# A graph-attention kernel on eight cores: seven direct sums for fourteen, a fourth bank for early h, matmuls of ones in TensorE's idle stretches

## The chip, the cores and the metric

The program runs on all 8 cores of one Trainium2 chip. Each core does the same work on its own 1024 of the 8192 rows; no core waits for another. The metric is the device time in microseconds (us) of the slowest core. Below, PE is TensorE, DVE is VectorE, ACT is ScalarE, POOL is GpSimd and SP is SyncE.

## What is computed

One layer of graph attention over a dense 8192 x 8192 adjacency, with a residual and a layer norm:

```python
h = input @ W                                   # 8192 x 128
e = leaky_relu((h @ a_src)[:, None] + (h @ a_dst)[None, :], negative_slope=0.2)
valid = (adj > 0) & (h.sum(axis=1) != 0)[None, :]
att = where(valid, softmax(where(valid, e, NEG), axis=1), 0.0)
L = valid.sum(axis=1)
attention = where(att >= 1e-4, att, 0.0) * L[:, None]      # and 0 where the row's top is not above 1e-4
y = x + elu(h + attention @ h)
out = (y - mean(y)) / sqrt(var(y) + 1e-5)
```

## The kernel before

A core's 1024 rows are cut into chunks of 384, 384 and 256 columns (c = 0, 1, 2), and the 8192 neighbours into 64 tiles of 128 (j = 0 to 63); "tile (c, j)" is a 128 x 384 or 128 x 256 block of the transposed attention matrix. The exponential of the leaky relu is factored, so that no exponential is taken per element. Each tile goes through these steps:

- a mask of 0 and 1 from the adjacency, made on DVE (`masks`, L763) or, for four units of four tiles in chunk 0 (`ACT_MASKED`), on ACT (L705). POOL issues the loads (L498), each behind a wait until PE is done with the unit that held the place before.
- the weights q, on DVE (`weights`, L866, one instruction a tile) or, for tiles 19, 31, 43 and 55 of chunk 0 (`POOLED`), on POOL (L554 and L558);
- `branches` on ACT (L658): which side of the relu each element is on;
- `row_stats` on PE: narrow matmuls that sum mask and branch into a bank of row sums (three of 4 columns, L1241, and three of 7 columns, L1249). For the tiles in `DIRECT` (chunk 0, every second tile from 26 to 52) there is no branch on ACT: PE sums q itself by one 1 x 384 matmul in f32 (L1256). After the last one, ACT copies the summed row (`direct_row`, L717, at tile 59) and PE turns it into the row sums by three matmuls (`direct_turned`, L1266, ahead of tile 62);
- when all 64 tiles of a chunk are summed, a chain of small steps makes the threshold of each row: `row_sums` on DVE (L884 to L889), `threshold` on POOL (L575 to L589), `odd_tau` on DVE (L895, L898), `tau_to_all` on PE (L1282), `tau_copy` on ACT (L666);
- `kept`, which sets the elements under the threshold to 0: on DVE (L877), or by `over` on ACT (L697) and a product on POOL (L545);
- `products` on PE: 128 x 128 by 128 x 384 in f32, two records each (L1296), into the output.

While PE multiplies tile (c, j), the other engines make the weights and branches of chunk c + 1, eight to ten tiles ahead of it (`LEAD`). PE takes the row sums of four of these tiles ahead of every four products.

Before the first tile, `h_group` on PE (L1165) makes the first three of 16 groups of h = x W, four tiles each, into three banks of PSUM (`h_ps`, `NHB` = 3); the other thirteen stand between the row sums of chunk 0, after every third tile. ACT copies each group out (`h_copy`, L613), and POOL scales it. Ahead of the first groups stands a transpose of `d_least` (L1216); DVE reads it in `too_spread` (L833, after its tile 8), which sets a flag for a fallback path.

The order on each engine is the order of the code: one program per engine, joined by semaphores. At the very start PE runs nine matmuls of ones that nobody reads (`keep_busy`, L1143).

Of the kernel before, what the change touches and what calls it, by code (L numbers as in the profile page):

```python
# [6 lines left out]
P = 128  # L7
# [6 lines left out]
def factored_attention(nc, flag, xT, x_own, adjT, W_a, out):  # L14
# [53 lines left out]
    OUT_AT = 3  # L68
    WARM = (7, 1, 1)


    DIRECT = tuple(range(26, 54, 2))
    DIRECT_COPY_AT, DIRECT_TURN_AT = 59, 62
# [7 lines left out]
    MASK_LEAD = 2  # L81
    GATE_AT = 40
    ACT_MASKED = (9, 11, 13, 14)
# [4 lines left out]
    NH = NT // HB  # L88
    QUADS = 4
    NQ = NH // QUADS  # L90
    LAST_ROW = NX * XC - XC
    BY_COLUMNS = XC // P
    ROWS = 32 * (QUADS - 1) + 3
    NHB = 3
    ALPHA, THR, EPS = 0.2, 1e-4, 1e-5
# [10 lines left out]
    with ctx:  # L106
# [13 lines left out]
        Wa = sb("Wa", [P, 3])  # L120
# [55 lines left out]
        o_ps = bank("o_ps")  # L176
        h_ps = [acc_ps[0], acc_ps[1], o_ps]
        s_ps, k_ps = rho_ps, tau_ps[0]
# [424 lines left out]
        def _(act):  # L603
# [13 lines left out]
            for g in range(NQ):  # L617
                act.wait_ge(rows_done, g + 1)
                nc.scalar.copy(sd_rows[:, g * 512:(g + 1) * 512], h_ps[g % NHB][0:ROWS, :])\
                  .then_inc(rows_copied, 1)  # L620
# [138 lines left out]
        def _(dve):  # L759
# [6 lines left out]

            for bank in h_ps:
                nc.vector.memset(bank[:, :], 0.0).then_inc(banks_zeroed, 1)
# [216 lines left out]
            for c in range(NC):  # L985
                for j in range(NT):
# [12 lines left out]
                    if c + 1 < NC and j == ODD_AFTER[c + 1]:  # L999
                        odd_tau(c + 1)  # L1000
                    if j == GATE_AT:
                        row_gate(c)
# [135 lines left out]
        def _(pe):  # L1138
            def keep_busy(times):

                ones = ones_col[:, :].broadcast_to([P, P])
                for _ in range(times):
                    nc.tensor.matmul(rho_ps[0][:, 0:P], ones, ones, start=True, stop=True)  # L1143

            pe.wait_ge(ones_ready, 1)
            keep_busy(WARM[0])

            pe.wait_ge(consts_ready, 3)
            pe.wait_ge(weights_loaded, 16)
            nc.tensor.transpose(k_ps[:, 0:P], W_sb[:, :], ident[:, :]).then_inc(WT_done, 1)  # L1150
            keep_busy(WARM[1])
            pe.wait_ge(WT_copied, 1)
            nc.tensor.matmul(k_ps[:, P:P + 3], WT_sb[:, :], a3[:, :], start=True, stop=True)\
              .then_inc(Wa_done, 1)
            keep_busy(WARM[2])
            pe.wait_ge(Wa_copied, 1)

            def h_group(g):
                if g >= NHB:
                    pe.wait_ge(h_copied, g + 1 - NHB)  # L1160
                else:
# [21 lines left out]

            pe.wait_ge(banks_zeroed, NHB)
            for g in range(NQ):
                if g >= NHB:
                    pe.wait_ge(rows_copied, g + 1 - NHB)
                for q in range(QUADS):
                    b = QUADS * g + q
                    if b * 512 >= LAST_ROW:  # L1190
                        break
                    if b * 512 % XC == 0:
                        pe.wait_ge(x_loaded[b * 512 // XC], 16)
                    last = nc.tensor.matmul(h_ps[g % NHB][32 * q:32 * q + 3, :], Wa[:, :],  # L1194
                                            xT_sb[:, b * 512:(b + 1) * 512], start=True, stop=True)
# [17 lines left out]
            spread_s(NRC[0], 4)  # L1213
            pe.wait_ge(least_ready, 1)
            pe.wait_ge(K_ready, 2)
            nc.tensor.transpose(k_ps[0:1, 0:P], d_least[:, :], ident[:, :]).then_inc(least_turned, 1)  # L1216

            def row_stats(c, j):
# [16 lines left out]
                if j == 0 and c == 1:  # L1235
                    pe.wait_ge(cols_copied, NQ + 1)
                if j == 0 and c == 2:
# [70 lines left out]
            for g in range(NHB):  # L1308
                h_group(g)
            for j in range(NT):  # L1310
                if j == DIRECT_TURN_AT:
                    direct_turned()
                row_stats(0, j)
                if j % 3 == 2 and NHB + j // 3 < NH:
                    h_group(NHB + j // 3)
            pe.wait_ge(h_copied, NH)
            summed = NT
            for c in range(NC):
                for j in range(NT):

                    if j % GROUP == 0:
                        due = weights_until(c, j - 1)
                        for g in range(summed, due):
                            row_stats(g // NT, g % NT)
                            if g == NT + TAU_AFTER - 1:
                                tau_to_all(0)
                        summed = due
                    if c + 1 < NC and j == TAU_AT[c]:
                        tau_to_all(c + 1)
                    products(c, j)  # L1330
                    if c and j == OUT_AT + 2:
                        turn_out(c - 1)
# [110 lines left out]
```

## Time and profile before

| | us |
|---|---|
| median of 3 runs (lowest to highest) | 226.29 (225.16 to 228.49) |
| the profiled execution's own time | 224.3 |
| its span, slowest core (core 3) | 222.4 |
| spans of the 8 cores | 221.1 to 222.4 |

The 1.9 us between the profiled execution's time and its span lie around the span. The granted clock of a row is a share of 2.4 GHz: 1.00 is 2.4 GHz and 0.50 is 1.2 GHz. In a timeline row the first number is the start, the second the time from the first start to the last end of the instructions merged in the row, and the bracket the idle time of the engine ahead of it with what ended it.

### The profile page before, as it was taken

Reading aid. Unit: us, or ns where it says so; the run is one execution under the profiler, and the core shown is the slowest. Engines: PE = TensorE matmul, PEld = TensorE weight load, DVE = VectorE, ACT = ScalarE, POOL = GpSimd, SP = SyncE. Lnnn points to the kernel's source line nnn. Section 1 sums busy time; section 2 is a strip of 40 time slices with the busy share of each in tenths; the row PEclk is TensorE's granted clock in tenths of the full one; section 3 lists DMA queues with packets and bytes.
Section 4 is the critical chain, followed back from the end, with each engine's and each line's share of the span. In section 5 each row is a group of like instructions: output and inputs, shape, how many; then the busy total and the mean of one; then the engine's idle time right before and its main releaser. Section 6 shows DMA issues by size and latency. Waiting matters only on the chain.

```text
span 222.4 us, 4638 instructions; the slowest of 8 cores (221.1 to 222.4 us)
## 1 busy us (share of the span) xinstructions
PE 197.2 (89%) x1635; PEld 132.1 (59%) x1635; DVE 182.4 (82%) x422; ACT 161.1 (72%) x326; POOL 137.8 (62%) x199
## 2 busy tenths in 40 slices
PE   8577939989997599999999999999999999999950
PEld 7015839856536446656566655666565657888830
DVE  2011999999992899999999499999999568999933
ACT  3121699999968889999999979999969917821010
POOL 2034397999751478888988876976938867920000
PEclk9999788999997559999999999999999999999995
DMA  6999999999699967755855414566600003000011
GB/s 139 323 281 191 157 153 154 144 140 154 88 146 146 153 115 126 126 85 96 141 97 94 83 24 88 94 97 94 97 1 1 0 4 94 1 0 3 35 41 32
DMA packets 6511, 22.47 MB, mean 101 GB/s; under 512 B 720, under 2 KB 1232, under 8 KB 6480
## 3 DMA queue, kind: packets, MB, share of 16 engines
q0 software_dynamic: 4608, 16.78, 48.9%
q1 hardware_dynamic: 1872, 5.31, 7.9%
q8 instruction: 15, 0.25, 0.5%
q14 instruction: 16, 0.13, 0.2%
HBM read 38.34 MB, written 0.52 MB: 175 GB/s over the span
## 4 chain that ended last, share of the span: by engine, by line
PE 64%; DVE 15%; DMA 6%; ACT 6%; POOL 3%; issue 3%; SPq 2%; DVEq 0%; ACTq 0%
PE acc_ps L1296 47%; DVE q_sb L866 8%; DMA q_sb<-in_xT 6%; PE stat_ps L1241 5%; PE tau_ps L1256 4%; PE stat_ps L1249 4%; DVE mask L763 3%; ACT branch L658 3%; POOL q_sb L545 3%; SPq L454 2%; PE acc_ps L1165 1%; ACT above L697 1%; DVE q_sb L877 1%; PE tau_ps L1203 1%; PE stat_ps L1266 1%
## 5 line engine op out<-in xcount | busy, mean ns | idle before, releaser
L1296 PE MATMUL acc_ps<-q_sb,hD 128*128 128x384 f32 (+1 forms) x384 | 123.4, 468 | 0.9 <-POOL q_sb L545 0.8
L658 ACT ACTIVATE branch<-q_sb,b_steep 128x384 bf16<-128x384 f32 (+1 forms) x178 | 94.5, 574 | 9.3 <-DVE q_sb L866 7.0
L545 POOL TENSOR_TENSOR q_sb<-q_sb,above 128x384 f32<-128x384 f32 (+1 forms) x94 | 83.7, 908 | 21.2 <-ACT above L697 19.4
L866 DVE SCALAR_TENSOR_TENSOR q_sb<-rho_ps,b_col,mask 128x384 f32<-128x384 f32 (+1 forms) x188 | 96.0, 560 | 0.1
L1296 PEld LDWEIGHTS acc_ps<-q_sb,hD 128*128 128x128 f32 x384 | 70.2, 192 | 34.3 <-POOL q_sb L545 9.5
L697 ACT ACTIVATE above<-tau_row,E_steep 128x384 bf16<-128x384 f32 (+1 forms) x94 | 54.6, 592 | 1.1 <-POOL q_sb L545 0.2
L1241 PEld LDWEIGHTS stat_ps<-mask_parts,mask 128*128 128x128 bf16 x512 | 29.0, 97 | 30.1 <-ACT branch L658 15.9
L1241 PE MATMUL stat_ps<-mask_parts,mask 128*128 128x4 bf16 (+1 forms) x512 | 32.1, 167 | 9.8 <-ACT branch L658 5.2
L877 DVE SCALAR_TENSOR_TENSOR q_sb<-tau_ps,E_even,q_sb 128x256 f32<-128x256 f32 (+1 forms) x70 | 32.9, 514 | 2.1 <-ACT tau_row L666 2.1
L498 POOL DMA_DIRECT2D mask<-in_adjT x32 | 20.0, 634 | 21.4 <-DMA q_sb<-in_xT 13.0
L1249 PE MATMUL stat_ps<-branch_parts,branch 128*128 128x7 bf16 x470 | 29.2, 167 | 0.0
L763 DVE TENSOR_SCALAR mask<-mask 128x1536 bf16<-128x1536 bf16 (+2 forms) x28 | 27.0, 965 | 0.1
L1249 PEld LDWEIGHTS stat_ps<-branch_parts,branch 128*128 128x128 bf16 x470 | 23.6, 96 | 0.0
L877 DVE SCALAR_TENSOR_TENSOR q_sb<-rho_ps,E_even,q_sb 128x384 f32<-128x384 f32 x28 | 16.6, 607 | 0.0
L536 POOL TENSOR_TENSOR hD<-hD,D_sb 128x512 f32<-128x512 f32 x14 | 15.3, 1108 | 0.2
L1165 PE MATMUL acc_ps<-W_a_sb,q_sb 128*128 128x128 f32 x88 | 14.2, 314 | 0.0
L1165 PEld LDWEIGHTS acc_ps<-W_a_sb,q_sb 128*128 128x128 f32 x88 | 12.5, 222 | 1.4 <-issue 1.3
L777 DVE COPY cols<-stat_ps 128x12 f32<-128x12 f32 x8 | 0.8, 162 | 13.3 <-PE stat_ps L1180 13.3
L1256 PE MATMUL tau_ps<-q_sb,D_sb 128*1 128x384 f32 x28 | 11.3, 484 | 0.0
L673 ACT COPY oT<-acc_ps 128x384 f32<-128x384 f32 (+1 forms) x3 | 1.3, 437 | 11.1 <-PE acc_ps L1296 11.1
L1194 PE MATMUL acc_ps<-q_sb,Wa 128*3 128x512 f32 x20 | 5.1, 592 | 3.9 <-DMA q_sb<-in_xT 3.8
L884 DVE TENSOR_REDUCE sums<-stat_ps 128x3 f32<-128x9 f32 (+1 forms) x3 | 0.5, 167 | 9.7 <-PE stat_ps L1249 9.7
(130 smaller groups left out, 120.3 us busy)
## 6 DMA issues: line engine op xcount, KB each, us to landing
mask<-in_adjT POOLq DMA_DIRECT2D x16, 384.0 KB, 8.0
mask<-in_adjT POOLq DMA_DIRECT2D x8, 768.0 KB, 7.4
q_sb<-in_xT SPq DMA_DIRECT2D x8, 512.0 KB, 9.3
mask<-in_adjT POOLq DMA_DIRECT2D x8, 512.0 KB, 5.7
q_sb<-in_x_own SPq DMA_DIRECT2D x1, 512.0 KB, 3.7
out_dram<-q_sb SPq DMA_DIRECT2D x2, 192.0 KB, 2.1
out_dram<-q_sb SPq DMA_DIRECT2D x1, 128.0 KB, 2.6
W_a_sb<-in_W_a SPq DMA_DIRECT2D x1, 65.0 KB, 2.3
```

Of the source, the lines that this page charges most:

```text
L498: pool.dma_start(mask_unit(n), adjT[c][n - UNIT0[c]]).then_inc(adj_loaded[slot(n)], 16)
L545: nc.gpsimd.tensor_tensor(place, place, above[:, m % NB, 0:WIDTHS[c]], ALU.mult)\
L658: nc.scalar.activation(branch[:, n % NV, 0:WIDTHS[c]], weights_of(c, j)[0], ACT.Sigmoid, bias=b_steep[:, j:j + 1], scale=STEEP).then_inc(b ...
L697: nc.scalar.activation(above[:, m % NB, 0:WIDTHS[c]], tau_row[:, c % 2, 0:WIDTHS[c]], ACT.Sigmoid, bias=E_steep[:, j:j + 1], scale=-STEEPER)\
L763: nc.vector.tensor_scalar(mask_unit(n), mask_unit(n), 0.0, None, ALU.is_gt)\
L866: nc.vector.scalar_tensor_tensor(out=place, in0=rho_ps[c % 2][:, 0:WIDTHS[c]], scalar=b_col[:, j:j + 1], in1=mask_of(c, j), op0=ALU.max, o ...
L877: nc.vector.scalar_tensor_tensor(out=place, in0=tau_ps[c % 2][:, 0:WIDTHS[c]], scalar=E_even[:, j:j + 1], in1=place, op0=ALU.is_le, op1=AL ...
L1165: last = nc.tensor.matmul(h_ps[g % NHB][:, t * F:(t + 1) * F], xT_sb[:, j * P:(j + 1) * P], W_sb[:, :], start=True, stop=True)
L1241: last = nc.tensor.matmul(stat[:, SK * i + 3:SK * i + (4 if direct else 7)], m[:, i * P:(i + 1) * P], mask_parts[:, j, 3:4 if direct else ...
L1249: last = nc.tensor.matmul(stat[:, SK * i:SK * i + 7], branch[:, at, i * P:(i + 1) * P], branch_parts[:, j, :], start=False, stop=(j == NT ...
L1256: last_direct = nc.tensor.matmul(k_ps[0:1, 0:WIDTHS[0]], D_sb[:, j, :], weights_of(c, j)[0], start=(j == DIRECT[0]), stop=(j == DIRECT[-1]))
L1296: nc.tensor.matmul(acc_ps[c % 2][:, 0:WIDTHS[c]], hD[:, j, :], weights_of(c, j)[0], start=(j == 0), stop=(j == NT - 1)).then_inc(mm_done, 1)
```

## The change

- `DIRECT` holds every fourth tile from 26 to 50: seven tiles in place of fourteen. The other seven get a branch on ACT and six narrow matmuls on PE like any tile.
- `NHB` is 4: the second bank of row sums, free until chunk 1, takes the fourth h group, so that four groups stand ahead of the first tile and twelve between the tiles. (The first stage of the kernel, which used the same three banks, keeps them as `rows_ps`.) PE's first row sum of chunk 1 waits until all of h is copied.
- Ten matmuls of ones stand behind the four h groups (`WARM_START`), and the transpose of `d_least` behind them.
- One matmul of ones stands ahead of the row sums of each of the tiles 57 to 63 of chunk 0, one ahead of each of the tiles 0 to 7 of chunk 1, and three ahead of the first product.
- `row_gate` (two small instructions on DVE) stands at tile 62 of chunk 1's loop and at tile 30 of chunk 2's, where it stood at tile 40 in all three.

```diff
+    WARM_START = 10
+    WARM_TILES, WARM_LEAD, WARM_LAST = 1, 1, 3
+    WARM_FROM = 57
-    DIRECT = tuple(range(26, 54, 2))
+    DIRECT = tuple(range(26, 54, 4))
-    GATE_AT = 40
+    GATE_AT = (40, 62, 30)
-    NHB = 3
+    NRB, NHB = 3, 4
...
-        h_ps = [acc_ps[0], acc_ps[1], o_ps]
+        h_ps = [acc_ps[0], acc_ps[1], o_ps, stat_ps[1]]
+        rows_ps = h_ps[:NRB]
...
-                    if j == GATE_AT:
+                    if j == GATE_AT[c]:
                         row_gate(c)
...
-            def keep_busy(times):
+            def keep_busy(bank, times):
                 ones = ones_col[:, :].broadcast_to([P, P])
                 for _ in range(times):
-                    nc.tensor.matmul(rho_ps[0][:, 0:P], ones, ones, start=True, stop=True)
+                    nc.tensor.matmul(bank[:, P:2 * P], ones, ones, start=True, stop=True)
...
-            pe.wait_ge(least_ready, 1)
-            pe.wait_ge(K_ready, 2)
-            nc.tensor.transpose(k_ps[0:1, 0:P], d_least[:, :], ident[:, :]).then_inc(least_turned, 1)
...
                 if j == 0 and c == 1:
-                    pe.wait_ge(cols_copied, NQ + 1)
+                    pe.wait_ge(h_copied, NH)
...
             for g in range(NHB):
                 h_group(g)
+            pe.wait_ge(K_ready, 2)
+            keep_busy(k_ps, WARM_START)
+            pe.wait_ge(least_ready, 1)
+            nc.tensor.transpose(k_ps[0:1, 0:P], d_least[:, :], ident[:, :]).then_inc(least_turned, 1)
             for j in range(NT):
+                if j >= WARM_FROM:
+                    pe.wait_ge(h_copied, NH)
+                    keep_busy(o_ps, WARM_TILES)
                 if j == DIRECT_TURN_AT:
                     direct_turned()
                 row_stats(0, j)
...
                         for g in range(summed, due):
+                            if c == 0 and j == 0:
+                                keep_busy(o_ps, WARM_LEAD)
                             row_stats(g // NT, g % NT)
...
                         summed = due
+                        if c == 0 and j == 0:
+                            keep_busy(o_ps, WARM_LAST)
```

On PE, from the spreading of the source terms (`cols`) to the first tile, the order before was this (L1165 is an h group, L1241 the first tile):

```order
L1173 MATMUL rho_ps<-ident,cols 128x128 x4
L1216 MATMUL tau_ps<-ident,d_least 1x128
L1165 MATMUL acc_ps<-W_a_sb,q_sb 128x128 x8
L1165 MATMUL o_ps<-W_a_sb,q_sb 128x128 x4
L1241 MATMUL stat_ps<-mask_parts,mask 128x4 x3
```

In the same place of the changed kernel, whose lines are four higher here (L1147 is a matmul of ones, L1313 the transpose of `d_least`):

```order
L1177 MATMUL rho_ps<-ident,cols 128x128 x4
L1169 MATMUL acc_ps<-W_a_sb,q_sb 128x128 x8
L1169 MATMUL o_ps<-W_a_sb,q_sb 128x128 x4
L1169 MATMUL stat_ps<-W_a_sb,q_sb 128x128 x4
L1147 MATMUL tau_ps<-ones_col 128x128 x10
L1313 MATMUL tau_ps<-ident,d_least 1x128
L1241 MATMUL stat_ps<-mask_parts,mask 128x4 x3
```

One h group, four matmuls, has come ahead of the first tile, and the transpose that DVE waits for now stands behind fourteen more matmuls.

On PE, at tiles 61, 62 and 63 of chunk 0 (a pair of L1241 and L1249 is a tile, L1266 is `direct_turned`), before:

```order
L1241 MATMUL stat_ps<-mask_parts,mask 128x4 x3
L1249 MATMUL stat_ps<-branch_parts,branch 128x7 x3
L1266 MATMUL stat_ps<-ones_col,direct_row 128x1 x3
L1241 MATMUL stat_ps<-mask_parts,mask 128x4 x3
L1249 MATMUL stat_ps<-branch_parts,branch 128x7 x3
L1241 MATMUL stat_ps<-mask_parts,mask 128x4 x3
L1249 MATMUL stat_ps<-branch_parts,branch 128x7 x3
```

and in the changed kernel:

```order
L1241 MATMUL stat_ps<-mask_parts,mask 128x4 x3
L1249 MATMUL stat_ps<-branch_parts,branch 128x7 x3
L1147 MATMUL o_ps<-ones_col 128x128
L1266 MATMUL stat_ps<-ones_col,direct_row 128x1 x3
L1241 MATMUL stat_ps<-mask_parts,mask 128x4 x3
L1249 MATMUL stat_ps<-branch_parts,branch 128x7 x3
L1147 MATMUL o_ps<-ones_col 128x128
L1241 MATMUL stat_ps<-mask_parts,mask 128x4 x3
L1249 MATMUL stat_ps<-branch_parts,branch 128x7 x3
```

Two matmuls of ones have come between tile 61 and the end of the row sums of chunk 0.

On ACT, from tile 28 to the mask that stands at tile 37, before (L613 copies an h group, L705 is a mask, L658 a branch):

```order
L613 COPY hD<-acc_ps 128x512
L705 ACTIVATE mask<-mask,edge_col 128x1536
L658 ACTIVATE branch<-q_sb,b_steep 128x384
L613 COPY hD<-acc_ps 128x512
L658 ACTIVATE branch<-q_sb,b_steep 128x384 x2
L613 COPY hD<-o_ps 128x512
L658 ACTIVATE branch<-q_sb,b_steep 128x384
L705 ACTIVATE mask<-mask,edge_col 128x1536
```

and in the changed kernel, with the lines four higher:

```order
L617 COPY hD<-acc_ps 128x512
L662 ACTIVATE branch<-q_sb,b_steep 128x384
L709 ACTIVATE mask<-mask,edge_col 128x1536
L662 ACTIVATE branch<-q_sb,b_steep 128x384
L617 COPY hD<-o_ps 128x512
L662 ACTIVATE branch<-q_sb,b_steep 128x384 x3
L617 COPY hD<-stat_ps 128x512
L662 ACTIVATE branch<-q_sb,b_steep 128x384 x2
L709 ACTIVATE mask<-mask,edge_col 128x1536
```

The branches of tiles 28, 32 and 36 are new there, three between the same copy and the same mask, and everything behind them on ACT stands that much later in its queue.

## Rows read from the trace of the kernel before

**Rows 1.** The page: PE's busy time, the granted clock in 40 slices, the chain by engine.
```profile
PE 197.2 (89%) x1635; PEld 132.1 (59%) x1635; DVE 182.4 (82%) x422; ACT 161.1 (72%) x326; POOL 137.8 (62%) x199
...
PEclk9999788999997559999999999999999999999995
...
PE 64%; DVE 15%; DMA 6%; ACT 6%; POOL 3%; issue 3%; SPq 2%; DVEq 0%; ACTq 0%
```
**Rows 2.** Timeline of ACT, core 3: tiles 27 to 63 of chunk 0, then chunk 1.
```profile
46.65 0.62 ACT L658 ACTIVATE branch<-q_sb,b_steep 128x384 bf16<-128x384 f32 x1 [0.49 <-DVE q_sb L866]
47.17 0.57 ACT L613 COPY hD<-acc_ps 128x512 f32<-128x512 f32 x1
47.64 1.57 ACT L705 ACTIVATE mask<-mask,edge_col 128x1536 bf16<-128x1536 bf16 x1
...
65.98 2.65 ACT L658 ACTIVATE branch<-q_sb,b_steep 128x384 bf16<-128x384 f32 x5 [2.20 <-POOL q_sb L558]
...
68.89 2.64 ACT L658 ACTIVATE branch<-q_sb,b_steep 128x384 bf16<-128x384 f32 x5
73.08 2.72 ACT L658 ACTIVATE branch<-q_sb,b_steep 128x384 bf16<-128x384 f32 x5 [1.55 <-DVE q_sb L866]
```
**Rows 3.** Timeline of PE, core 3: a direct sum, the turned row, tile 63.
```profile
65.52 0.81 PE L1256 MATMUL tau_ps<-q_sb,D_sb 128*1 128x384 f32 x2
...
70.32 1.44 PE L1266 MATMUL stat_ps<-ones_col,direct_row 1*128 1x1 f32 x6
...
71.87 0.22 PE L1241 MATMUL stat_ps<-mask_parts,mask 128*128 128x4 bf16 x3
```
**Rows 4.** Timeline of DVE, core 3: weights of tiles 46 to 57, then the first row sums.
```profile
57.06 5.86 DVE L866 SCALAR_TENSOR_TENSOR q_sb<-rho_ps,b_col,mask 128x384 f32<-128x384 f32 x11
...
72.21 0.17 DVE L884 TENSOR_REDUCE sums<-stat_ps 128x3 f32<-128x9 f32 x1 [3.97 <-PE stat_ps L1249]
...
72.44 2.71 DVE L866 SCALAR_TENSOR_TENSOR q_sb<-rho_ps,b_col,mask 128x384 f32<-128x384 f32 x5
```
**Rows 5.** Timeline of POOL, core 3: the load ahead of the weights of tile 55.
```profile
63.73 0.59 POOL L498 DMA_DIRECT2D mask<-in_adjT  x1 [1.51 <-PE stat_ps L1241]
```
**Rows 6.** Windows, core 3: busy of PE, PEld, DVE, ACT, POOL; clock; DMA share, GB/s.
```profile
46.00:66.00 20.00, 19.52 (x201) 10.18 (x197) 20.00 (x39) 17.25 (x28) 16.52 (x20) 1.00 0.90 137
66.00:69.00 3.00, 2.18 (x44) 1.44 (x42) 2.12 (x4) 3.00 (x7) 0.61 (x1) 1.00 0.96 117
69.00:72.00 3.00, 2.25 (x29) 2.14 (x30) 0.00 (x0) 2.53 (x5) 0.00 (x0) 0.61 1.08 164
...
77.00:83.00 6.00, 5.45 (x14) 2.62 (x15) 5.95 (x11) 5.32 (x11) 3.73 (x4) 0.50 0.73 124
```
**Rows 7.** Line L884: ns min/median/max, first and last start; core 0, then core 3.
```profile
L884 DVE TENSOR_REDUCE sums<-stat_ps x3: 164/168/170, 71.4 to 176.9; 128x3 f32<-128x9 f32 x2, 128x2 f32<-128x6 f32 x1
...
L884 DVE TENSOR_REDUCE sums<-stat_ps x3: 164/168/169, 72.2 to 177.8; 128x3 f32<-128x9 f32 x2, 128x2 f32<-128x6 f32 x1
```
**Rows 8.** Timeline of PE: the first four products; core 0, then core 3.
```profile
76.94 4.67 PE L1296 MATMUL acc_ps<-q_sb,hD 128*128 128x384 f32 x8
...
77.73 5.74 PE L1296 MATMUL acc_ps<-q_sb,hD 128*128 128x384 f32 x8
```
**Rows 9.** Timeline, core 3: ACT's last branches of chunk 1; PE's last row sum of it.
```profile
126.73 1.42 ACT L658 ACTIVATE branch<-q_sb,b_steep 128x384 bf16<-128x384 f32 x3
...
127.57 0.21 PE L1241 MATMUL stat_ps<-mask_parts,mask 128*128 128x4 bf16 x3
```
**Rows 10.** Timeline, core 3: PE from the third h group to the fourth; DVE's `too_spread`.
```profile
26.44 1.06 PE L1165 MATMUL o_ps<-W_a_sb,q_sb 128*128 128x128 f32 x8
31.47 0.21 PE L1241 MATMUL stat_ps<-mask_parts,mask 128*128 128x4 bf16 x3 [3.97 <-POOL branch_parts L442]
...
31.92 1.92 PE L1165 MATMUL acc_ps<-W_a_sb,q_sb 128*128 128x128 f32 x8
...
31.68 0.27 DVE L833 TENSOR_REDUCE span<-tau_ps 1x1 f32<-1x128 f32 x1
```

More of the change, by code:

```diff
@@ L618, in _ @@
                 act.wait_ge(rows_done, g + 1)
-                nc.scalar.copy(sd_rows[:, g * 512:(g + 1) * 512], h_ps[g % NHB][0:ROWS, :])\
+                nc.scalar.copy(sd_rows[:, g * 512:(g + 1) * 512], rows_ps[g % NRB][0:ROWS, :])\
                   .then_inc(rows_copied, 1)
@@ L764, in masks @@
                   .then_inc(mask_done, 1)
-            for bank in h_ps:
+            for bank in rows_ps:
                 nc.vector.memset(bank[:, :], 0.0).then_inc(banks_zeroed, 1)
@@ L1138, in _ @@
         def _(pe):
-            def keep_busy(times):
+            def keep_busy(bank, times):
                 ones = ones_col[:, :].broadcast_to([P, P])
                 for _ in range(times):
-                    nc.tensor.matmul(rho_ps[0][:, 0:P], ones, ones, start=True, stop=True)
+                    nc.tensor.matmul(bank[:, P:2 * P], ones, ones, start=True, stop=True)
             pe.wait_ge(ones_ready, 1)
-            keep_busy(WARM[0])
+            keep_busy(rho_ps[0], WARM[0])
             pe.wait_ge(consts_ready, 3)
@@ L1150, in _ @@
             nc.tensor.transpose(k_ps[:, 0:P], W_sb[:, :], ident[:, :]).then_inc(WT_done, 1)
-            keep_busy(WARM[1])
+            keep_busy(rho_ps[0], WARM[1])
             pe.wait_ge(WT_copied, 1)
@@ L1154, in _ @@
               .then_inc(Wa_done, 1)
-            keep_busy(WARM[2])
+            keep_busy(rho_ps[0], WARM[2])
             pe.wait_ge(Wa_copied, 1)
@@ L1182, in turn_rows @@
                 last.then_inc(cols_done, 1)
-            pe.wait_ge(banks_zeroed, NHB)
+            pe.wait_ge(banks_zeroed, NRB)
             for g in range(NQ):
-                if g >= NHB:
-                    pe.wait_ge(rows_copied, g + 1 - NHB)
+                if g >= NRB:
+                    pe.wait_ge(rows_copied, g + 1 - NRB)
                 for q in range(QUADS):
@@ L1193, in _ @@
                         pe.wait_ge(x_loaded[b * 512 // XC], 16)
-                    last = nc.tensor.matmul(h_ps[g % NHB][32 * q:32 * q + 3, :], Wa[:, :],
+                    last = nc.tensor.matmul(rows_ps[g % NRB][32 * q:32 * q + 3, :], Wa[:, :],
                                             xT_sb[:, b * 512:(b + 1) * 512], start=True, stop=True)
```

## The prediction, made before the changed kernel ran

> **What bounds the kernel now.** The page comes first: PE is busy for 89% of the span and carries 64% of the chain that ended last, and the granted clock falls in two places, the longer time in the thirteenth to fifteenth of the 40 slices, up to about 83 us [rows 1]. That reads as if PE decided everything and the lost clock were lost time. The timelines of the single engines say otherwise for the stretch that this change touches. From 47.17 on ACT runs its queue with hardly a gap: start to start a copy of h takes 0.47, a mask 1.48 (its 1.57 less the overlap with the next), a branch 0.51 [rows 2]. Between 47.17 and the branch of tile 55 at 65.98 stand seven copies, four masks and fourteen branches, 7 x 0.47 + 4 x 1.48 + 14 x 0.51 = 16.35 us of 18.81. ACT idled for 2.46 there, 2.20 of it in one wait for POOL's weights of tile 55 [rows 2]; POOL was late because the load ahead of them waited 1.51 for PE's row sums [rows 5]. So PE's fourteen direct sums (two records of a direct sum span 0.81 [rows 3], PE busy for 19.5 of 20 us [rows 6]) reach ACT by way of POOL. Behind tile 55 ACT has no gap until chunk 0 is done.
>
> The end of that stretch is the first row sum on DVE, at 72.21, after an idle time of 3.97 [rows 4]. What came last there was PE: the branch of tile 63, the fourth of the five that start at 68.89 [rows 2], ended at 71.03 (four times 0.51 and an overlap of 0.1), but PE spent 70.32 to 71.7 on the turned row, so that tile 63 started at 71.87 [rows 3], and 0.34 later DVE had its sum. From then on the chain is one of latencies: DVE's five weights from 72.44 to 75.06 [rows 4], the threshold, ACT, the first product at 77.73 [rows 8].
>
> Behind it, the span between the first row sums of chunks 0 and 2 is 105.5 on core 0 and 105.6 on core 3 [rows 7], although the first four products took 4.67 on core 0 and 5.74 on core 3 [rows 8]. A product that is 1 us slower changes nothing 100 us later, so PE isn't what decides in the loop of chunk 0. ACT is, by a little: of the three branches that start at 126.73 the first is the last of chunk 1 (0.51 and an overlap of 0.1: it ends at about 127.34), and PE's sum of that tile starts at 127.57 [rows 9]. If PE had been faster all through that loop, 0.2 us could have been won there.
>
> **The sum, part by part.** It is made against the profiled execution, 224.3 us (span 222.4 and 1.9 around it), which is 2.0 under the median of the runs shown, 226.29.
>
> *Seven more branches on ACT.* 7 x 0.51 = 3.57. PE loses seven direct sums there; each pair of records starts about 0.74 apart from the next work (0.81 less overlap) and six narrow matmuls take 0.16, so PE gets free by some 5 us, its row sums follow ACT at once, and POOL's load no longer waits past the point where ACT needs tile 55 (by the same steps ACT reaches it at 67.1, POOL has it at about 65.1). All of the 2.46 of idle time is filled: 3.57 - 2.46 = +1.11. The branch of tile 61 then ends at 71.1 and that of tile 63 at 72.14. DVE has its own new waits: the masks of tiles 52 and 56, which ACT makes, come at 61.2 and 64.6 by that sum, where DVE wants them at 60.2 (the seventh of the eleven weights from 57.06, 0.53 apart [rows 4]) and 62.8. That is 1.0 and 1.8, which the 3.97 of idle time behind the last weights covers; if masks came 1 us later still, DVE would be late for the first row sum as well.
>
> *Matmuls of ones at tiles 57 to 63.* A 128 x 128 matmul in f32 has two records; four of them take 1.06 at full clock [rows 10], so one costs 0.24, and 0.44 at half (1.92 for four in a row that lies nearly whole at half clock [rows 10]). In front of tiles 57 to 61 they hide in PE's waits for ACT while 0.24 + 0.16 is less than 0.51. At tiles 62 and 63 they don't: behind tile 61 (71.17 to 71.33) come one of ones, the turned row, tile 62, one of ones, tile 63. The turned row took 1.44 at half clock [rows 3, 6], 1.37 without its tail; at full clock I take half, 0.70. At full clock: 71.33 + 0.24 + 0.70 + 0.16 + 0.24 = 72.67, and 0.34 on, the first row sum at 73.0, +0.8 against 72.21. At half clock 0.44 + 0.16 is more than 0.51: PE falls behind from tile 57 on, starts tile 61 at 71.2, and ends with 71.4 + 0.44 + 1.37 + 0.16 + 0.44 + 0.34 = 74.15, +1.9.
>
> Which clock it is, the rows bound only. After 66 to 69, in which PE had narrow matmuls alone (2.18 busy of 3), the clock fell inside the next window [rows 6]. With seven direct sums fewer and no h group behind tile 35, the narrow stretch begins earlier, near 54, with one direct sum in some 3 us, and masks on ACT leave PE nothing to do for 1.5 at a time; the ones begin only at tile 57, near 68.4. So I expect half clock at the start of the ones and full clock before they end, and take +1.2 between +0.8 and +1.9. All of it goes on: ACT, DVE and POOL wait for this row sum.
>
> *Full clock at the first products.* They go from 5.74 to some 2.8, half of it: 2.9 us for PE. By the last branch of chunk 1 on ACT [rows 9] no more than 0.2 of it is kept. I take -0.2; the ends are 0 and -2.9. The Trainium skill ("TensorE: Matmul & The Clock Gate", part 1 on the HAM clock gate) says that TensorE's throttled state is its default and that activity lifts it, and on this the rows of the granted clock agree [rows 1, 6]. By that rule the ones return the whole 2.9 if PE decides, and the sum would be 224.3 + 0.8 - 2.9; by the two cores that differ in these products and not behind them [rows 7, 8], it is 224.3 + 1.2 - 0.2. I go by the cores.
>
> *The start.* PE waited 3.97 ahead of tile 0, for POOL [rows 10]. The fourth h group (1.0) and ten matmuls of ones (2.4) fill it from 27.5 to 30.9 and the transpose of `d_least` ends near 31.2, 0.5 before DVE reads it at 31.68 [rows 10]: no cost. The half clock that PE had at its next h group (1.92 for four, against 1.06) goes away, but ACT didn't wait for those groups, so nothing is won. If the ones ran at half clock, DVE would wait; that is a rival below.
>
> *Gates.* Two instructions on 128 x 3 numbers, nearest row 0.17 for one [rows 4], moved in DVE's queue where it waits later anyhow: 0, between -0.3 and +0.3. The wait for all of h at chunk 1 was met long before.
>
> Sum: 224.3 + 1.2 - 0.2 = 225.3, which is +1.0; on the median of the runs that is 227.3 us.
>
> **Rivals.**
>
> *PE decides after all (faster).* The chain of the page runs over PE's products [rows 1]; if PE kept its 2.9 us lead, with full clock at tiles 57 to 63, the time would be 226.29 + 0.8 - 2.9 = 224.2, or 223.4 if PE and not ACT had also set the row sum. Against it: ACT's gapless queue, and the two cores. Chance 0.20.
>
> *The clock falls all the same.* The ones come too late or too thinly; tiles 57 to 63 run at half clock, and the first products as before. The change then doesn't do what it says: +1.9, 228.2. For it: the clock stayed at half from 70 to 83 although PE was busy for 5.45 of 6 us from 77 on [rows 6]. Chance 0.20.
>
> *DVE waits for the transpose behind the ones (slower).* If the clock is at half when the ten of ones run, they and the h group take 10 x 0.44 + 1.8 = 6.2 from 27.5, the transpose ends near 34.0, and DVE stands 2.3 at 31.68. ACT follows DVE at tile 27 (it waited 0.49 there [rows 2]), so that all of it arrives: 226.29 + 1.0 + 2.3 = 229.6. It decides as soon as the transpose ends after 31.7. Against it: the clock was full before the wait, and nothing idles there now. Chance 0.10.
>
> **How the numbers follow.** The forecast of 227.3, with +0.6 to +1.7 on the median (226.9 to 228.0), has 0.45; the rivals 0.20, 0.20 and 0.10; 0.05 is left for what I don't see. The range has to take in the faster rival and the slower one: 223.5 to 229.7. Two per cent of the median is 4.5 us, about what a measurement of this kernel can tell from no change. No case here reaches 221.8 or 230.8 by its own sum; I give 0.04 for faster, 0.91 for the same and 0.05 for slower.
>
> **What would show it.** Right: ACT's wait ahead of tile 55 is gone, and its branches run on to about 72; the first row sum on DVE lies at 73.0 to 74.2; the first products take near 3 us and yet the distance from the first row sum of chunk 0 to that of chunk 2 stays at 105.3 to 105.6; DVE shows two new waits for ACT's masks, at 60 and 63; no idle time of PE over 1 us between 27.5 and 31. Wrong: a first row sum at or before 72.2; a distance under 104; a wait of DVE ahead of `too_spread`.

## The result, and the profile after

| | before | after |
|---|---|---|
| median of 4 runs each (lowest to highest), us | 226.05 (225.16 to 228.49) | 228.76 (227.56 to 230.57) |
| ratio, 95% interval | | 1.0179 (1.0132 to 1.0226) |
| profiled execution, us | 224.3 | 229.08 |
| its spans, 8 cores, us | 221.1 to 222.4 | 225.0 to 227.2 |

The changed kernel is slower: 0.0179 x 226.05 = 4.0 us, with 3.0 to 5.1 by the interval. The forecast was +1.0. The ratio is taken over the fast runs alone, without executions in which a die shows a lower granted clock, and so isn't the quotient of the two medians (2.7 us apart). Whether the change costs more than two per cent, for which the forecast gave 0.05, the interval leaves open.

The page after, again of core 3: busy times, the granted clock in 40 slices, the chain by engine and by line.

```profile
PE 205.6 (91%) x1698; PEld 143.3 (63%) x1698; DVE 186.1 (82%) x422; ACT 164.3 (72%) x333; POOL 137.8 (61%) x199
...
PEclk9678899679955558999999999999999999999996
...
PE 55%; DMA 11%; DVE 11%; ACT 9%; issue 6%; POOL 5%; SPq 1%; ACTq 0%; DVEq 0%
PE acc_ps L1296 42%; DMA mask<-in_adjT 6%; DVE q_sb L870 6%; ACT branch L662 5%; DMA q_sb<-in_xT 5%; PE o_ps L1147 4%; PE stat_ps L1241 4%; PE stat_ps L1249 4%; POOL q_sb L549 3%; DVE mask L767 3%; ACT above L701 2%; POOL mask L502 1%; SPq L458 1%; ACT mask L709 1%; DVE q_sb L881 1%
```

PE is busier than before [rows 1], and the matmuls of ones (L1147), meant for idle stretches, now hold 4% of the chain. The stretch of half clock is four slices long where it was three. The windows of core 3 show where it begins and ends (busy of PE, PEld, DVE, ACT, POOL with counts; granted clock; DMA share; GB/s):

```profile
60.00:63.00 3.00, 1.20 (x17) 0.54 (x16) 2.53 (x6) 3.00 (x5) 1.26 (x2) 0.91 0.23 33
63.00:69.00 6.00, 4.70 (x62) 1.93 (x63) 4.20 (x8) 6.00 (x11) 3.13 (x4) 0.50 0.81 130
69.00:77.00 8.00, 7.82 (x76) 7.10 (x76) 3.85 (x10) 4.74 (x10) 0.61 (x1) 0.50 1.02 154
77.00:85.00 8.00, 7.83 (x74) 7.12 (x72) 6.73 (x14) 6.04 (x12) 4.07 (x11) 0.50 0.53 100
85.00:88.00 3.00, 3.00 (x9) 1.73 (x9) 3.00 (x7) 3.00 (x7) 1.82 (x3) 0.78 0.44 92
```

Before, the clock fell inside 69 to 72 [rows 6]. Now it falls near 62, in a stretch where PE is busy for 1.20 of 3 us, and stays at 1.2 GHz (0.50) for 22 us, although PE has hardly a gap from 69 on (7.82 and 7.83 busy of 8). It rises only with the products, in the last window. The other cores are alike: the clock is 0.50 on all eight from 66 to 84. The Trainium skill ("TensorE: Matmul & The Clock Gate", part 1 on the HAM clock gate) says that the gate is set by how busy TensorE has lately been. The busy column of this trace doesn't bear that out for these ones: it fills, and the clock doesn't come back. The column is the profile's, in which the ends of matmuls are modelled, so it need not be the activity that the gate sees.

That the clock falls so early is not the work of the ones: the two kernels below with seven direct sums and no ones in this stretch also show 0.50 on all eight cores from 66 to 69.

PE's timeline of core 3 (start, time, line, operands, count; in brackets the idle time ahead): the ten ones at the start, the ones ahead of tiles 57 and 58, the ones ahead of the turned row, tile 63, the threshold's spread (L1282), the three last ones, the first four products.

```profile
27.91 2.40 PE L1147 MATMUL tau_ps<-ones_col 128*128 128x128 f32 x20
30.15 0.27 PE L1313 MATMUL tau_ps<-ident,d_least 128*1 128x128 f32 x1
32.67 0.22 PE L1241 MATMUL stat_ps<-mask_parts,mask 128*128 128x4 bf16 x3 [2.25 <-ACT branch L662]
...
69.58 0.78 PE L1147 MATMUL o_ps<-ones_col 128*128 128x128 f32 x2
70.14 0.27 PE L1241 MATMUL stat_ps<-mask_parts,mask 128*128 128x4 bf16 x3
70.27 0.22 PE L1249 MATMUL stat_ps<-branch_parts,branch 128*128 128x7 bf16 x3
70.35 0.77 PE L1147 MATMUL o_ps<-ones_col 128*128 128x128 f32 x2
...
73.44 0.77 PE L1147 MATMUL o_ps<-ones_col 128*128 128x128 f32 x2
74.15 1.44 PE L1266 MATMUL stat_ps<-ones_col,direct_row 1*128 1x1 f32 x6
...
76.26 0.27 PE L1241 MATMUL stat_ps<-mask_parts,mask 128*128 128x4 bf16 x3
...
80.69 0.88 PE L1282 MATMUL tau_ps<-ident,tau_sb 128*128 128x128 f32 x3
...
83.54 1.63 PE L1147 MATMUL o_ps<-ones_col 128*128 128x128 f32 x6
84.96 3.43 PE L1296 MATMUL acc_ps<-q_sb,hD 128*128 128x384 f32 x8
```

Start to start, one of ones takes 70.14 - 69.58 = 0.56 and a tile with it 70.35 - 69.58 = 0.77, where ACT makes a branch every 0.51. PE falls 0.26 further behind ACT with every tile. From the first to the last row, PE's tile 63 comes 76.26 - 32.67 = 43.59 after tile 0; before it was 71.87 - 31.47 = 40.40 [rows 3, 10].

ACT and DVE of core 3 in the same stretch, each in a timeline:

```profile
65.69 5.17 ACT L662 ACTIVATE branch<-q_sb,b_steep 128x384 bf16<-128x384 f32 x10
...
71.11 2.63 ACT L662 ACTIVATE branch<-q_sb,b_steep 128x384 bf16<-128x384 f32 x5
77.52 2.71 ACT L662 ACTIVATE branch<-q_sb,b_steep 128x384 bf16<-128x384 f32 x5 [3.78 <-DVE q_sb L870]
...
81.61 0.48 ACT L670 COPY tau_row<-tau_ps 128x384 f32<-128x384 f32 x1 [0.56 <-PE tau_ps L1282]
```

```profile
30.87 0.56 DVE L767 TENSOR_SCALAR mask<-mask 128x1536 bf16<-128x1536 bf16 x1 [1.51 <-DMA mask<-in_adjT]
...
62.38 1.67 DVE L870 SCALAR_TENSOR_TENSOR q_sb<-rho_ps,b_col,mask 128x384 f32<-128x384 f32 x3 [0.47 <-ACT mask L709]
...
65.84 1.14 DVE L870 SCALAR_TENSOR_TENSOR q_sb<-rho_ps,b_col,mask 128x384 f32<-128x384 f32 x2 [1.80 <-ACT mask L709]
...
76.65 0.17 DVE L888 TENSOR_REDUCE sums<-stat_ps 128x3 f32<-128x9 f32 x1 [4.12 <-PE stat_ps L1249]
```

ACT has no wait ahead of tile 55 any more, and DVE has two new waits for ACT's masks. ACT's last five branches start 71.11 - 32.67 = 38.44 after tile 0 (68.89 - 31.47 = 37.42 before [rows 2, 10]), so ACT itself lost 1.02 on this core. But the first row sum on DVE waits for PE, and the copy of the threshold on ACT waits for PE too (0.56). The first DVE row is a late load on this core alone; it moves core 3 as a whole by 1.2 and isn't of the change (by the medians of the cores tile 0 starts at 31.2 before and 31.0 after).

Line L888 (L884 before) on core 0 and core 3: the first row sum of chunk 0 and that of chunk 2.

```profile
L888 DVE TENSOR_REDUCE sums<-stat_ps x3: 164/166/168, 75.1 to 181.3; 128x3 f32<-128x9 f32 x2, 128x2 f32<-128x6 f32 x1
...
L888 DVE TENSOR_REDUCE sums<-stat_ps x3: 164/166/168, 76.6 to 182.8; 128x3 f32<-128x9 f32 x2, 128x2 f32<-128x6 f32 x1
```

The distance is 106.2 on both; it was 105.5 and 105.6 [rows 7]. Core 3 adds up: 1.20 for its start, (76.65 - 32.67) - (72.21 - 31.47) = 3.24 up to the first row sum, and 0.6 behind it: 5.0, against the 4.8 by which its span grew.

### The profile page after: what moved, and what is told of

It is laid out like the page before. It is cut to its first block, busy times and chain, and to the rows that moved or that the text cites. A ratio compares the mean times of both kernels' runs of the same rounds, so it can differ in the third digit from the quotient of the medians.

```text
span 227.2 us, 4777 instructions; the slowest of 8 cores (225.0 to 227.2 us)
## 1 busy us (share of the span) xinstructions
PE 205.6 (91%) x1698; PEld 143.3 (63%) x1698; DVE 186.1 (82%) x422; ACT 164.3 (72%) x333; POOL 137.8 (61%) x199
## 4 chain that ended last, share of the span: by engine, by line
PE 55%; DMA 11%; DVE 11%; ACT 9%; issue 6%; POOL 5%; SPq 1%; ACTq 0%; DVEq 0%
PE acc_ps L1296 42%; DMA mask<-in_adjT 6%; DVE q_sb L870 6%; ACT branch L662 5%; DMA q_sb<-in_xT 5%; PE o_ps L1147 4%; PE stat_ps L1241 4%; PE stat_ps L1249 4%; POOL q_sb L549 3%; DVE mask L767 3%; ACT above L701 2%; POOL mask L502 1%; SPq L458 1%; ACT mask L709 1%; DVE q_sb L881 1%
## 5 line engine op out<-in xcount | busy, mean ns | idle before, releaser
L1296 PE MATMUL acc_ps<-q_sb,hD 128*128 128x384 f32 (+1 forms) x384 | 120.9, 461 | 1.1 <-POOL q_sb L549 1.0
L662 ACT ACTIVATE branch<-q_sb,b_steep 128x384 bf16<-128x384 f32 (+1 forms) x185 | 97.4, 568 | 10.4 <-DVE q_sb L870 10.2
L1241 PEld LDWEIGHTS stat_ps<-mask_parts,mask 128*128 128x128 bf16 x512 | 31.4, 101 | 26.6 <-ACT branch L662 14.3
L1241 PE MATMUL stat_ps<-mask_parts,mask 128*128 128x4 bf16 (+1 forms) x512 | 32.8, 168 | 8.0 <-ACT branch L662 7.1
L1249 PE MATMUL stat_ps<-branch_parts,branch 128*128 128x7 bf16 x491 | 30.5, 167 | 0.0
L1249 PEld LDWEIGHTS stat_ps<-branch_parts,branch 128*128 128x128 bf16 x491 | 24.8, 97 | 0.0
L1147 PE MATMUL o_ps<-ones_col 128*128 128x128 f32 x36 | 13.1, 479 | 0.0
L1169 PE MATMUL acc_ps<-W_a_sb,q_sb 128*128 128x128 f32 x64 | 10.1, 312 | 0.0
L1198 PE MATMUL acc_ps<-q_sb,Wa 128*3 128x512 f32 x20 | 7.1, 860 | 2.8 <-DMA q_sb<-in_xT 2.8
L1169 PEld LDWEIGHTS acc_ps<-W_a_sb,q_sb 128*128 128x128 f32 x64 | 9.0, 219 | 0.7 <-issue 0.7
L1147 PEld LDWEIGHTS o_ps<-ones_col 128*128 128x128 f32 x36 | 8.9, 315 | 0.0
```

Source lines behind the costliest of these rows:

```text
L662: nc.scalar.activation(branch[:, n % NV, 0:WIDTHS[c]], weights_of(c, j)[0], ACT.Sigmoid, bias=b_steep[:, j:j + 1], scale=STEEP).then_inc(b ...
L1147: nc.tensor.matmul(bank[:, P:2 * P], ones, ones, start=True, stop=True)
L1241: last = nc.tensor.matmul(stat[:, SK * i + 3:SK * i + (4 if direct else 7)], m[:, i * P:(i + 1) * P], mask_parts[:, j, 3:4 if direct else ...
L1249: last = nc.tensor.matmul(stat[:, SK * i:SK * i + 7], branch[:, at, i * P:(i + 1) * P], branch_parts[:, j, :], start=False, stop=(j == NT ...
L1296: nc.tensor.matmul(acc_ps[c % 2][:, 0:WIDTHS[c]], hD[:, j, :], weights_of(c, j)[0], start=(j == 0), stop=(j == NT - 1)).then_inc(mm_done, 1)
```

## The experiments

Four distances are read on every core from the timelines, and their medians over the eight cores stand in the table: from PE's first row sum of tile 0 to DVE's first row sum (A), from there to the first product (B), the time of the first four products (C), and from the first row sum of chunk 0 to that of chunk 2 (D). They leave out when a core starts: tile 0 lies up to 3.9 us apart between cores of one run.

| kernel | A | B | C | D | time to before, 95% |
|---|---|---|---|---|---|
| before | 40.7 | 5.5 | 5.7 | 105.6 | 1 |
| after | 43.9 | 8.3 | 3.8 | 106.2 | 1.0179 (1.0132 to 1.0226) |
| after without the tail's ones | 41.7 | 5.5 | 4.9 | 105.5 | 1.0058 (1.0007 to 1.0109) |
| after with fourteen direct sums | 40.9 | 8.3 | 3.6 | 106.2 | 1.0051 (1.0011 to 1.0090) |
| before with seven direct sums | 41.6 | 5.5 | 5.8 | 105.5 | 1.0057 (1.0022 to 1.0091) |
| start alone | 39.8 | 5.5 | 5.6 | 105.5 | 0.9992 (0.9947 to 1.0037) |
| gates alone | 40.8 | 5.5 | 5.3 | 105.5 | 0.9987 (0.9952 to 1.0021) |
| after, ones at tiles 57 to 63 alone | 43.9 | 5.5 | 5.2 | 105.5 | 1.0111 (1.0055 to 1.0166) |
| fourteen, wide ones | 39.9 | 6.8 | 2.9 | 105.7 | 0.9989 (0.9949 to 1.0028) |
| seven, wide ones | 42.6 | 6.6 | 3.1 | 105.6 | 1.0040 (1.0011 to 1.0069) |
| before, POOL's weights a tile earlier | 38.7 | 5.5 | 5.8 | 105.5 | 0.9994 (0.9948 to 1.0039) |
| before, turned row earlier | 40.1 | 5.5 | 5.0 | 105.5 | 0.9970 (0.9936 to 1.0004) |
| before, both | 38.6 | 5.5 | 5.5 | 105.5 | 0.9994 (0.9939 to 1.0050) |
| start, gates and both | 40.6 | 5.5 | 5.2 | 105.5 | 0.9984 (0.9952 to 1.0016) |

### The parts one by one

Without the ones of the tail (seven direct sums, start and gates kept):

```diff
-    WARM_TILES, WARM_LEAD, WARM_LAST = 1, 1, 3
+    WARM_TILES, WARM_LEAD, WARM_LAST = 0, 0, 0
```


> The changed kernel without the ones at tiles 57 to 63, ahead of tiles 0 to 7 of chunk 1 and ahead of the first product. Theory A (the ones at half clock are the loss: 0.57 each, so that PE takes 0.78 a tile where ACT takes 0.51): the first row sum on DVE comes about 1.0 after that of the kernel before on the same core, not 2.7 to 4.4; the first product follows it by 5.5 us again, not 8.3; ratio 1.003 to 1.006. Theory B (the seven more branches on ACT are the loss): first row sum and time stay as in the changed kernel, ratio 1.013 or more.

With the ones of the tail, but fourteen direct sums as before:

```diff
-    DIRECT = tuple(range(26, 54, 4))
+    DIRECT = tuple(range(26, 54, 2))
```


> The changed kernel with the fourteen direct sums again, the ones kept. Theory A: it hangs on the clock at the first of the ones, near 66.5. If it is full there and the ones hold it, PE keeps up with ACT and the time is that of the kernel before within 0.5 us, first products near 2.9; if it falls all the same, PE falls behind as in the changed kernel and the time is 2 us over the kernel before. Theory B: no extra branch, so the time of the kernel before or better, whatever the clock.

The kernel before, with seven direct sums and nothing else:

```diff
-    DIRECT = tuple(range(26, 54, 2))
+    DIRECT = tuple(range(26, 54, 4))
```


> The kernel before with seven direct sums, nothing else. Theory A: ACT's branch of tile 63 about 1.1 later, first row sum 0.8 to 1.2 later, ratio 1.003 to 1.006. Theory B: 3 us or more later, ratio 1.013 or more.

The changed kernel's start alone (fourth bank, ten ones; the tail without ones, fourteen direct sums, all gates at 40):

```diff
-    WARM_TILES, WARM_LEAD, WARM_LAST = 1, 1, 3
+    WARM_TILES, WARM_LEAD, WARM_LAST = 0, 0, 0
-    DIRECT = tuple(range(26, 54, 4))
+    DIRECT = tuple(range(26, 54, 2))
-    GATE_AT = (40, 62, 30)
+    GATE_AT = (40, 40, 40)
```


> The kernel before with the fourth bank for h, the ten matmuls of ones at the start and the transpose behind them, nothing else. Theories A and B: 0, ratio 0.998 to 1.002, with full clock between 32 and 35. Theory C (the start is the loss, by later masks or a wait of DVE ahead of the flag): first row sum 1 us or more later, ratio 1.004 or more.

The kernel before with the gates alone:

```diff
-    GATE_AT = 40
+    GATE_AT = (40, 62, 30)
...
-                    if j == GATE_AT:
+                    if j == GATE_AT[c]:
```


> The kernel before, with the row gates alone at tile 62 of chunk 1's loop and at tile 30 of chunk 2's (40 before). The theory so far leaves nothing for this part: from PE's first row sum of chunk 0 to DVE's first row sum 40.7 us, 5.5 from there to the first product, 105.4 to 105.5 between the first row sums of chunks 0 and 2, and a ratio of 0.995 to 1.005. The rival is that a part of the +1.8% lies behind the last row sum, where the gate of chunk 2 now stands: then those three distances are as before, and the time from the last row sum to the end of the span is longer by over 0.5 us.

Neither start nor gates change the time by more than its interval. From the last row sum to the end of the span the median core takes 44.5 before, 44.4 after and 44.4 with the gates alone, so nothing is lost there either. Seven direct sums cost 0.57% alone; with start and gates but without the ones of the tail it is 0.58%. That is 1.3 us each, with about 0.8 of uncertainty for the one and 1.1 for the other, and A grows by 0.9 and 1.0. What is left of A, 43.9 - 41.7 = 2.2, comes with the ones, and the +0.6 in D comes and goes with them too.

In A the start is not nothing: alone it takes 40.7 to 39.8, and seven of its eight cores lie under the lowest core of the kernel before (40.04). ACT's wait for POOL ahead of tile 55, 2.2 on every core before, is 0.3 on four of them and 1.5 to 2.2 on the others. With seven direct sums nothing of this gain is left (41.7 against 41.6). So the seven sums cost 0.9 from the kernel before, but 1.9 from the start alone; 0.9 us is too little for the time to show it.

The surprise is the kernel with fourteen direct sums, in which the clock is full when the ones begin. Windows and PE's timeline, core 2:

```profile
66.00:69.00 3.00, 2.60 (x40) 2.22 (x40) 1.96 (x3) 3.00 (x8) 0.62 (x1) 1.00 1.04 158
69.00:72.00 3.00, 3.00 (x24) 2.67 (x23) 0.00 (x0) 1.52 (x4) 0.00 (x0) 0.54 0.95 117
72.00:78.00 6.00, 5.83 (x60) 5.20 (x58) 4.36 (x13) 3.96 (x8) 2.29 (x9) 0.50 0.81 131
```

```profile
68.72 0.47 PE L1147 MATMUL o_ps<-ones_col 128*128 128x128 f32 x2
...
69.22 0.76 PE L1147 MATMUL o_ps<-ones_col 128*128 128x128 f32 x2
69.91 1.44 PE L1266 MATMUL stat_ps<-ones_col,direct_row 1*128 1x1 f32 x6
```

The fall comes between the fifth and the sixth of ones, whose pair of records goes from 0.47 to 0.76, as it did in the kernel before without any ones. So "the ones come too late" is not the cause, or not the only one: these ones don't hold a full clock either, and by 75 to 78 it is 0.50 on all eight cores.

The cores of this one run also show what the clock costs. On cores 0, 1 and 7 it stayed full up to the last of the ones ahead of tiles 57 to 63, and there A is 39.6 to 39.7, as with the start alone (39.8). On the other five it fell at the fifth or sixth of them, and A is 40.6 to 41.4. ACT's wait for POOL doesn't make the difference: it is 0.3 on cores 0, 1 and 7, and also on cores 3 and 6, with 41.1 and 40.6. Core 0 on PE, the ones ahead of the turned row, the row, the ones ahead of tile 63:

```profile
67.92 0.47 PE L1147 MATMUL o_ps<-ones_col 128*128 128x128 f32 x2
...
68.31 0.82 PE L1266 MATMUL stat_ps<-ones_col,direct_row 1*128 1x1 f32 x6
...
69.23 0.47 PE L1147 MATMUL o_ps<-ones_col 128*128 128x128 f32 x2
```

So where the clock stayed full these ones show no cost in A; the loss ahead of the row sum comes with the half clock. They don't delay the fall either: before, it came between 69 and 72 on seven cores, and here it came before 69 on four.

### The ones at the tiles, apart from those behind the row sum

```diff
-    WARM_TILES, WARM_LEAD, WARM_LAST = 1, 1, 3
+    WARM_TILES, WARM_LEAD, WARM_LAST = 1, 0, 0
```


> The changed kernel with the ones of tiles 57 to 63 alone, none ahead of chunk 1's tiles or of the first product. If the ones cost in two places, as the runs so far read: from PE's first row sum of tile 0 to DVE's first row sum 43.9 as in the changed kernel (41.7 without ones), but from there to the first product 5.5 and to the last row sum 105.45, not 106.1; ratio 1.012 to 1.016. If the second place is a mere follow-up of the first: 106.1 stays.

PE's timeline and line L888, core 0:

```profile
71.82 0.77 PE L1147 MATMUL o_ps<-ones_col 128*128 128x128 f32 x2
72.52 1.44 PE L1266 MATMUL stat_ps<-ones_col,direct_row 1*128 1x1 f32 x6
...
74.64 0.27 PE L1241 MATMUL stat_ps<-mask_parts,mask 128*128 128x4 bf16 x3
...
78.36 0.90 PE L1282 MATMUL tau_ps<-ident,tau_sb 128*128 128x128 f32 x3
```

```profile
L888 DVE TENSOR_REDUCE sums<-stat_ps x3: 164/166/170, 75.0 to 180.5; 128x3 f32<-128x9 f32 x2, 128x2 f32<-128x6 f32 x1
```

A stays at 43.9 and D is back at 105.5: seven of ones make the 2.2, the eleven behind the row sum make the rest. The place of the rest is L1282. It starts 78.36 - 75.03 = 3.33 after the first row sum here, but 80.69 - 76.65 = 4.04 after it in the changed kernel, where one of ones stands ahead of each of the five tiles before it: +0.7, and D is +0.7. The first product comes 2.8 later (B 8.3 against 5.5), but of that no more than this 0.7 is left at chunk 2. The ratio, 1.0111, lies a little under what was expected, and its interval overlaps that of the changed kernel: it is the distances that tell the two places apart.

### Ones of another shape

One matmul of ones in bf16 with 512 columns in place of each 128-column one in f32, in the tail, with fourteen direct sums and with seven (POOL sets its column of ones, `ones_bf`, at the start):

```diff
+            def keep_warm(times):
+                for _ in range(times):
+                    nc.tensor.matmul(o_ps[:, 0:512], ones_bf[:, :].broadcast_to([P, P]),
+                                     ones_bf[:, :].broadcast_to([P, 512]), start=True, stop=True)
...
-                    keep_busy(o_ps, WARM_TILES)
+                    keep_warm(WARM_TILES)
...
-                                keep_busy(o_ps, WARM_LEAD)
+                                keep_warm(WARM_LEAD)
...
-                            keep_busy(o_ps, WARM_LAST)
+                            keep_warm(WARM_LAST)
```


> The changed kernel with the fourteen direct sums, and each matmul of ones behind tile 57 made 128 x 512 in bf16 (one record) in place of 128 x 128 in f32 (two). Theory A1 (the clock falls because matmuls of 128 columns behind f32 weight loads count for too little; wider ones hold it): the clock stays full up to the first product, whose four take near 2.9, the distance from the first to the last row sum of DVE is 105.3 to 105.5 and not 106.1, and the time is that of the kernel before or up to 1 us less. Theory A2 (nothing that waits for ACT once a tile holds it): the clock falls near 70 as with the narrow ones, ratio 1.003 to 1.008.

> The changed kernel with each matmul of ones behind tile 57 made 128 x 512 in bf16, seven direct sums kept. If the kind of ones decides over the clock and so over the loss: the clock, at half from 62 on, comes back before the first product, one of ones takes 0.22 after that, the span from tile 0 to the first row sum is 42 to 42.8, ratio 1.005 to 1.009. If the clock stays at half as with the narrow ones: 43.5 or more, ratio 1.013 or more.

The kernel with seven, core 0, windows and PE's timeline:

```profile
69.00:72.00 3.00, 3.00 (x28) 1.97 (x26) 0.80 (x2) 2.47 (x5) 0.00 (x0) 0.50 0.84 121
72.00:78.00 6.00, 5.46 (x61) 3.38 (x61) 4.24 (x12) 3.84 (x8) 2.27 (x9) 0.50 0.61 92
78.00:84.00 6.00, 5.47 (x51) 2.96 (x49) 5.96 (x11) 5.32 (x11) 3.75 (x4) 0.93 0.57 116
```

```profile
67.30 0.59 PE L1167 MATMUL o_ps<-ones_bf 128*128 128x512 bf16 x1
67.68 0.27 PE L1249 MATMUL stat_ps<-mask_parts,mask 128*128 128x4 bf16 x3
...
67.89 0.59 PE L1167 MATMUL o_ps<-ones_bf 128*128 128x512 bf16 x1
...
79.67 3.08 PE L1304 MATMUL acc_ps<-q_sb,hD 128*128 128x384 f32 x8
```

A wide one takes 0.38 at half clock from its start to the next tile, a tile with it 0.59 where it was 0.77, and A is 1.3 shorter than with the narrow f32 ones. The clock is back before the first products on this core (1.00 from 79.0 on), as on six of the eight, with PE busy for 5.46 of 6 us from 72 to 78, where core 0 of the changed kernel has 5.83. With fourteen direct sums it was 0.83 to 1.00 from 69 to 72 on six cores and half on the other two, but from 72 to 75 it was 0.50 to 0.66 on all eight: wide ones didn't hold it either, and the theory that they would (A1) fails. Neither kernel is faster than before, although the first four products take 2.9 and 3.1 in place of 5.7: the full clock that the ones were to bring is worth nothing in D (105.7 and 105.6).

### Versions meant to be faster

POOL's weights wanted one tile earlier (`POOL_LEAD`), the turned row two or three tiles earlier, both, and both on top of the new start and gates:

```diff
-    DIRECT_COPY_AT, DIRECT_TURN_AT = 59, 62
+    DIRECT_COPY_AT, DIRECT_TURN_AT = 57, 59
-    POOL_LEAD = 5
+    POOL_LEAD = 6
```
(The last two kernels have the row's copy and turn at 58 and 60.)

> The kernel before with POOL's weights one tile further ahead, so that those of tile 55 stand in front of the load that waits for PE. If ACT's queue sets the first row sum (my sum): ACT's wait of 2.2 ahead of tile 55 is gone, the row sum comes 1.5 to 2.8 earlier, ratio 0.988 to 0.994. If PE sets it by its direct sums: less than 0.5 earlier, ratio above 0.997.

> The kernel before with the copy of the direct row on ACT at tile 57 and its turning on PE ahead of tile 59 in place of 62. If the turned row stands between tile 61 and the first row sum, as I had it: row sum 0.6 to 0.9 earlier where the clock is at half there, 0.2 where it is full; ratio 0.996 to 0.999. If it hides: 0.

> The kernel before with POOL's weights one tile further ahead and the direct row copied at tile 58 and turned ahead of tile 60. By the sum: ACT ends chunk 0 some 2.3 earlier and PE follows at once; first row sum near 69.0 on the slowest core, 2.5 to 3.2 earlier, the rest of the span unchanged (105.4 to the last row sum), ratio 0.985 to 0.990. If something else comes last (DVE's own weights of tile 63 at 66.6, PE's direct sums): 0.992 or more.

> What the runs so far favour, together: fourteen direct sums, the fourth bank and the ten matmuls of ones at the start, the gates at the new tiles, no ones later, POOL's weights one tile further ahead, the direct row copied at tile 58 and turned ahead of tile 60. By the cores' medians: 38.5 from tile 0 to the first row sum (40.7 before), so 2 us less on most cores; on the slowest core, which a late start or slow masks on DVE decide, 0.5 to 1.5 less; ratio 0.993 to 0.998.

A falls by 2.0, 0.6 and 2.1 in the first three and by 0.1 in the last, but no time does by more than its interval; POOL's weights and both missed the ratios that were expected, and the last kernel the 38.5 expected for A. The turned row alone comes nearest: on seven cores it took 0.82 or 0.83 in place of 1.44 at half clock, and its ratio is 0.9970 with an interval that just reaches 1. With POOL's earlier weights, six cores had A at 38.5 to 38.8, and cores 4 and 7 had 40.6. The slowest core of that run was a third, core 0, whose tile 0 started at 33.90 (31.0 is the median). DVE's timeline of core 4, two masks of one form:

```profile
38.13 0.54 DVE L763 TENSOR_SCALAR mask<-mask 128x1536 bf16<-128x1536 bf16 x1
...
40.17 2.87 DVE L763 TENSOR_SCALAR mask<-mask 128x1536 bf16<-128x1536 bf16 x1
```

ACT waits for DVE's weights 4.0 us in all on this core and 1.5 on core 2, and the time is that of the slowest core. The last kernel has two masks of 2.47 on its core 0 between 38 and 51, and ACT waits for DVE's weights 3.5 us in all: there, what was won in ACT's queue became a wait for DVE.

## Why the prediction was wrong

Points in the order of the prediction:

- *What bounds the stretch*: right for the kernel before. ACT's queue sets it, PE isn't what decides behind chunk 0's row sum, and the first products may take 3 or 6 us without a trace 100 us later (C from 2.9 to 5.8, D from 105.5 to 105.7 wherever no narrow ones stand ahead of L1282).
- *Seven more branches on ACT*: right for the step from the kernel before. Forecast +1.11, read 1.02 on ACT's last five branches of core 3 and 0.9 in A of the kernel with seven direct sums and nothing else. The wait for POOL's weights went as said, and DVE got the two waits that were named, 0.47 and 1.80 for a forecast of 1.0 and 1.8.
- *Matmuls of ones at tiles 57 to 63*: this is the step that failed, in its price and in its clock. The price at half clock was taken as 0.44 from four in a row in an h group [rows 10]; between narrow matmuls it is 0.56. The tile itself, taken as 0.16, is 0.21 at half clock. Together that is 0.77 against ACT's 0.51, so that PE loses 0.26 a tile from tile 57 on. And "full clock before they end" didn't come: the clock was at half for all seven and for the eleven behind them. The sum allowed +0.8 to +1.9 for branches and ones together and took +1.2; A gave +3.2. The half-clock end was itself 1.3 too low. At full clock, as three cores of the kernel with fourteen direct sums show, the ones would have been as free as forecast; the turned row takes 0.82 there where 0.70 was assumed.
- *Behind the row sum*: the sum has no term for the ones ahead of chunk 1's first tiles. They stand ahead of L1282, by which PE spreads the threshold for `kept`, and cost 0.7.
- *Full clock at the first products*: 0, not -0.2. C fell to 3.8 and nothing came of it, as argued.
- *The start*: the ten ones ran at full clock, 2.40 as priced, and the transpose ended at 30.4 on core 3, ahead of DVE: right. That nothing would be won was not: alone the start makes A 0.9 shorter, of which the changed kernel keeps nothing. *Gates*: right, 0.

Of the rivals, "the clock falls all the same" named what happened, all but the first products, and priced it at +1.9; the measured A, +3.2, and the 0.7 behind the row sum make it +3.9, and 4.0 (3.0 to 5.1) was measured. "PE decides after all" would have needed a distance under 104; it is 106.2. The median of 228.76 lies outside the 226.9 to 228.0 of the forecast's own mechanism. That it lies inside 223.5 to 229.7 is luck: the upper end came from the wait for the transpose. "DVE waits for the transpose" didn't occur.

What stays open: why these ones don't bring back the full clock ahead of the products, when wider ones in bf16 do so on most cores, and why one of ones takes 0.56 between narrow matmuls and 0.44 in a row. Shape, type and the weight load of each changed together in the wide ones, and they weren't tried apart.

## What to carry to other kernels

A filler matmul is priced in the clock state and the neighbourhood in which it will run, not by a row of the same form at full clock or in a row of its like: here 0.24, 0.44 and 0.56 are matmuls of the same form. It is free only while it and the real work together fit into the period of the engine that PE waits for, so compare that sum with the period at half clock first; and a filler placed ahead of a small step on the chain (here the spread of the threshold) is on the chain itself. Before paying for a faster clock, look whether two cores that already differ in it differ anywhere later.

## What the runs showed of the hardware

- A stretch of PE that is busy for 7.8 of 8 us, twice, stayed at 1.2 GHz while PE ran 128-column ones in f32 between matmuls of 4 and 7 columns (0.50 from 69 to 85, core 3); where the clock was full when the ones began, it fell during them on all eight cores (fourteen direct sums).
- In the changed kernel the weight load of one of ones took 0.333 us at half clock (median of 36 records) and 0.190 at full clock (20 records); the matmul records took 0.421 and 0.273.
- The same mask on DVE (128 x 1536, bf16) took from 0.54 to 2.87 us on core 4 of the kernel with POOL's earlier weights. The two longest lie beside runs of POOL's products of h (two in a row, 2.04 us); that these are the cause was not tried.
